# The convolution's input stored as 4-byte words: both halves made in a small buffer and copied to their strided place by ScalarE

## Chip, cores and metric

The kernel runs on one core of a Trainium2 chip. The metric is device time in microseconds of one execution; the median of three runs stands for a version. The profile is of one execution.

## The reference, cut to what matters

For `x` of shape (4, 2048, 512) the block computes, in float32:

```python
x = x + 0.5 * ffn(layernorm(x))      # ffn: FFT over channels, complex matrix, inverse FFT, + bias
x = x + attn(layernorm(x))           # with, inside attn(x):
    h = layernorm(x, norm1_w, norm1_b)
    K = mix @ exp(-(tau * dt)[:, None] * t[None, :])
    h2 = causal_convolution(h over time, K) + D * h     # written with FFTs of length 2T
    x = x + h2
    g = gelu(layernorm(x, norm2_w, norm2_b) @ fc1_w.T + fc1_b)
    x = x + g @ fc2_w.T + fc2_b
x = x + 0.5 * ffn(layernorm(x))
```

Matrix products are made with float16 pairs: a float32 value is scaled and split into a high half (its rounding to float16) and a low half (what is left, in float16), and three products of halves are summed.

## The kernel before

The 8192 rows are 64 tiles of 128 rows; four tiles are a group, and 16 tiles are one of the four batches. After a preparation (constants, the FFT filter as one 512x512 matrix, the convolution's taps) there are three stages.

**First stage**, `each_tile`: one slot per tile on every engine, each engine running its own list in order. The engines' work on different tiles is shifted by fixed lags, written in the code as `Tile(g, quad, q, j, d)`: in slot s an engine works on tile s + d. In a slot:
- TensorE transposes tile s + 1 (L1410) and multiplies tile s by the filter matrix (L1418, 12 matmuls, and a bias matmul, L1425).
- ScalarE rounds the transposed tile s + 1 to its high half (L686), normalizes tile s + 2 (L692), writes the high half of the convolution's input of tile s - 8 (L704), and normalizes tile s - 6 into the small ring `uring` of four tiles (L711, `u_norm`).
- VectorE adds the product to tile s - 1 (L1095), makes the low half of the transposed tile s + 1 (L1049), takes statistics (L1103, L926, L913, and short instructions on 128x4 coefficients: L919, L937, L1027 to L1043), and writes the low half of the convolution's input of tile s - 8 (L1057, `u_low_part`).
- GpSimd multiplies tile s - 7 in `uring` by the norm's weights and adds its bias (L553, L556, `weigh`), and makes three vectors of powers per group (L525).
- The SP queue loads and stores the tiles of `x`.

For the last seven tiles (`DRAIN`) VectorE takes over work of GpSimd (L1068, L1071, `drained`; for the last group the multiplication stays with GpSimd, L549).

The halves of the convolution's input lie in `u_all`, in the order block of 128 channels, half, channel, tile: for one tile and one half, the 512 channels of a partition are 2-byte elements 128 bytes apart. The 64 tiles of one channel and half are neighbours, because TensorE reads them as the moving operand.

**Second stage**, the convolution: 64 blocks of eight channels. For each, TensorE makes the tiles' states (L1463, `states`, 3 matmuls of 512 columns), the part inside a tile (L1472, `inside`, 24 matmuls of 64 columns with the taps as stationary operand) and the part that comes from earlier tiles (L1481, `between`). VectorE scans the states (L1150), GpSimd scales them (L589), ScalarE and VectorE split them (L726, L1157), ScalarE writes the result to a staging area (L732, words of 4 bytes, 512 bytes apart). The SP queue loads the taps block by block (`load_taps`, L408, two transfers for each, four buffers in `taps`). `uring` occupies the taps' buffers 2 and 3, and the transposed tiles (`zt`) buffer 1, so taps for 0 and 1 are loaded when TensorE has done the last tile's product, those for 2 and 3 when the input is split.

**Third stage**: the second layer norm, the two products of the MLP (L1546, L1567) and the second FFT filter, group by group.

Of the kernel before, what the change touches and what calls it, by code (L numbers as in the profile page):

```python
# [38 lines left out]
GT = 4  # L39
# [3 lines left out]
OC = 8  # L43
# [18 lines left out]
def build(nc, x, wr, wi, ffn_bias, fc1t, fc2t, fc1b, fc2b, n1w, n1b, n2w, n2b, dskip, mixt, log_tau, log_dt,  # L62
# [8 lines left out]
    with ExitStack() as ctx:  # L71
# [52 lines left out]
        u_all = area(REG, 4 * REG).bitcast(F16).rearrange("p (b s c t) -> p b s c t", b=BLOCKS, s=2, c=BLK)  # L124
        u_flat = area(REG, 4 * REG).bitcast(F16)
# [63 lines left out]
        def scale(i):  # L189
# [33 lines left out]
                                                     ("u_norm", "u_weighted", "u_done", "u_high", "u_low")]  # L223
        last_weighted, drain_weighted, u_drained = [sem(n) for n in ("last_weighted", "drain_weighted", "u_drained")]
# [26 lines left out]
        def each_group(eng, step):  # L251

            step(0, 0, 0)
            step(1, 0, 1)
            with eng.Fori(1, PAIRS - 1) as pair:
                step(2 * pair, pair, 0)
                step(2 * pair + 1, pair, 1)
            step(GROUPS - 2, PAIRS - 1, 0)
            step(GROUPS - 1, PAIRS - 1, 1)

# [66 lines left out]
        def _(sp):  # L327
# [83 lines left out]
            sp.wait_ge(ffn_psum, TILES)  # L411
            load_taps(0)
            load_taps(1)
            sp.wait_ge(u_high, TILES)
            sp.wait_ge(u_low, TILES)
# [221 lines left out]
        def _(act):  # L637
# [42 lines left out]

            def slot(g, quad, q, j):
# [7 lines left out]
                if t.real:  # L689
                    act.wait_ge(x_coef, t.g + 1)  # L690
                    at_least(act, zt_psum, t.n - 3)
                    act.activation(ring[:, t.j, :], xbuf[t.q][:, t.j, :], ACT.Identity,  # L692
                                   scale=va[:, X_RSTD[t.q % 2], t.j:t.j + 1],
                                   bias=va[:, X_SHIFT[t.q % 2], t.j:t.j + 1]).then_inc(z_ready, 1)
                t = Tile(g, quad, q, j, -8)
                if t.real:
                    if isinstance(t.n, int) and t.n == 0:
                        act.wait_ge(fc1_stored, 16)
                        act.wait_ge(b1n_stored, 16)
                    if in_drain(t.n):  # L700
                        act.wait_ge(u_drained, t.n - DRAIN + 1)
                    else:
                        act.wait_ge(u_done, t.n + 1)
                    act.activation(u_all[:, :, 0, :, bass.ds(t.n, 1)],  # L704
                                   uring[:, t.j, :].rearrange("p (b c o) -> p b c o", b=BLOCKS, o=1), ACT.Copy)\
                       .then_inc(u_high, 1)
# [10 lines left out]
            each_tile(act, slot)  # L717

# [100 lines left out]
        def _(dve):  # L819
# [233 lines left out]
            def u_low_part(t):  # L1053
                if t.real:
                    dve.wait_ge(u_high, t.n + 1)
                    at = bass.ds(t.n, 1)
                    dve.tensor_tensor(u_all[:, :, 1, :, at],  # L1057
                                      uring[:, t.j, :].rearrange("p (b c o) -> p b c o", b=BLOCKS, o=1),
                                      u_all[:, :, 0, :, at], ALU.subtract).then_inc(u_low, 1)
# [84 lines left out]
            firsts = state_parts[:, :, :].rearrange("p i (c t) -> p i c t", t=PER_BATCH)[:, :, :, 0:1]  # L1144
            dve.memset(firsts, 0.0).then_inc(state_zero, 1)
# [206 lines left out]
        def _(pe):  # L1352
# [98 lines left out]
            per_block = BLK // OC  # L1451

            def u_part(o, part, channel, n):

                blk, place = divmod(o, per_block)
                at = ((blk * 2 + part) * BLK + place * OC + channel) * TILES
                return u_flat[:, at:at + n]
# [27 lines left out]
            pe.wait_ge(u_high, TILES)  # L1485
            pe.wait_ge(u_low, TILES)
# [125 lines left out]
```

## Time and profile before

| | |
|---|---|
| median of 3 runs | 2264.78 us (2264.18 to 2265.57) |
| profiled execution | 2266.64 us, span 2264.9 us |
| busy: TensorE matmul | 2054.4 us (91%) |
| busy: VectorE | 1334.3 us (59%) |
| busy: ScalarE | 766.9 us (34%) |
| busy: GpSimd | 596.4 us (26%) |
| mean granted TensorE clock | 0.959 |

The span is the time from the first to the last instruction. Busy times are unions over the whole span, so an engine that is busy all the time in one stage and little in others has a small share here. The granted clock is a share of 2.4 GHz; its two levels are 1.2 and 2.4 GHz. In a timeline a record can run past the start of the next one on the same engine, so the time that an instruction holds its engine is read from start to start.

### The profile page before, as it was taken

To read this page: it belongs to the slowest core of one execution; us is meant where nothing else is said; L and a number is where in the kernel's file an instruction comes from. 1 tells how busy PE (TensorE), PEld (TensorE's weight loads), DVE (VectorE), ACT (ScalarE), POOL (GpSimd) and SP (SyncE) were. 2 spreads that over 40 slices of the span, in tenths; PEclk is the share of its full clock that TensorE was granted. 3 is DMA by queue.
4 is the path that set the end of the run, shared out by engine and by line. 5 is a ranking of instruction groups with operands and counts; after the bars stand their busy time and mean duration, and the time that the engine had idled before them with its cause. 6 is when DMAs were issued, how large, how long until landed. Compare 5 with 4: busy or idle time off the path is not lost.

```text
span 2264.9 us, 28385 instructions
## 1 busy us (share of the span) xinstructions
PE 2054.4 (91%) x10640; PEld 1034.3 (46%) x10640; DVE 1334.3 (59%) x2099; ACT 766.9 (34%) x939; POOL 596.4 (26%) x416
## 2 busy tenths in 40 slices
PE   7976766639887999999999999999999999999998
PEld 6433323227663444444444444444444444444443
DVE  4899999987787273562726436273562726537242
ACT  1476676756563131221312213031230312213020
POOL 0177777755442021120201102021120211202001
PEclk9988898869897999999999999999999999999999
DMA  6243222138894001101011010101101011010000
GB/s 233 98 177 153 74 88 97 38 88 237 256 274 132 20 30 45 38 19 38 20 56 38 20 38 19 49 28 36 38 19 38 19 56 38 19 38 19 19 19 19
DMA packets 96119, 157.45 MB, mean 70 GB/s; under 512 B 7426, under 2 KB 41730, under 8 KB 95235
## 3 DMA queue, kind: packets, MB, share of 16 engines
q1 hardware_dynamic: 96004, 155.77, 20.9%
q8 instruction: 91, 1.49, 0.3%
q14 instruction: 24, 0.20, 0.0%
HBM read 100.69 MB, written 63.41 MB: 72 GB/s over the span
## 4 chain that ended last, share of the span: by engine, by line
PE 76%; DVE 8%; POOL 5%; issue 5%; ACT 2%; DMA 1%; SPq 1%; DVEq 0%; POOLq 0%; ACTq 0%
PE psum L1546 29%; PE psum L1567 29%; PE psum L1418 9%; PE psum L1410 3%; POOL taps L556 2%; DVE arena L1057 2%; PE psum L1472 2%; POOL taps L553 2%; POOL va L525 1%; ACT arena L704 1%; PE psum L1381 1%; PE psum L1463 1%; DVE ring L1150 1%; PE psum L1392 1%; PE psum L1399 1%
## 5 line engine op out<-in xcount | busy, mean ns | idle before, releaser
L1546 PE MATMUL psum<-arena 128*128 128x512 f16 x3072 | 678.3, 380 | 1.6 <-DVE arena L1267 1.5
L1567 PE MATMUL psum<-arena 128*128 128x512 f16 x3072 | 665.6, 379 | 0.0
L799 ACT ACTIVATE arena<-psum,b1p,sc 128x512 f32<-128x512 f32 x256 | 199.5, 779 | 1037.4 <-PE psum L1546 1037.4
L1567 PEld LDWEIGHTS psum<-arena 128*128 128x128 f16 x3072 | 300.6, 98 | 362.3
L1546 PEld LDWEIGHTS psum<-arena 128*128 128x128 f16 x3072 | 300.9, 98 | 353.4 <-issue 7.5
L525 POOL TENSOR_TENSOR va<-va,mhalf 128x4 f32<-128x4 f32 x80 | 108.8, 1364 | 1295.6 <-DVE va L919 1244.3
L1334 DVE SCALAR_TENSOR_TENSOR arena<-psum,sc,arena 128x512 f32<-128x512 f32 x64 | 48.1, 751 | 579.4 <-PE psum L1567 579.4
L1418 PE MATMUL psum<-m_parts,taps 128*128 128x512 f16 x768 | 211.3, 434 | 95.5 <-DVE taps L1049 79.5
L1311 DVE SCALAR_TENSOR_TENSOR arena<-arena,sc 128x512 f16<-128x512 f32 x256 | 243.8, 952 | 9.1
L1308 DVE TENSOR_SCALAR arena<-arena,sc 128x512 f16<-128x512 f32 x256 | 140.3, 548 | 107.6 <-ACT arena L799 107.3
L1057 DVE TENSOR_TENSOR arena<-taps,arena 128x512 f16<-128x512 f32 (+1 forms) x64 | 166.8, 2608 | 26.8 <-ACT arena L704 26.5
L1418 PE MATMUL psum<-m_parts,arena 128*128 128x512 f16 x768 | 177.8, 382 | 1.4 <-ACT arena L786 1.4
L704 ACT ACTIVATE arena<-taps 128x512 f16<-128x512 f32 (+1 forms) x64 | 165.2, 2589 | 36.0 <-POOL taps L556 24.6
L1418 PEld LDWEIGHTS psum<-m_parts,taps 128*128 128x128 f16 x768 | 79.5, 108 | 205.8 <-issue 132.5
L612 POOL TENSOR_TENSOR arena<-arena,b1s 128x512 f32<-128x512 f32 x64 | 92.6, 1448 | 114.5 <-DVE arena L1261 114.5
L1472 PEld LDWEIGHTS psum<-arena,taps 128*128 128x128 f16 x1536 | 105.6, 166 | 19.9 <-DMA taps<-taps_copies 7.9
L1418 PEld LDWEIGHTS psum<-m_parts,arena 128*128 128x128 f16 x768 | 75.6, 99 | 80.7 <-issue 2.8
L589 POOL TENSOR_TENSOR ring<-ring,mix_s 128x512 f32<-128x512 f32 x64 | 89.2, 1395 | 88.2 <-DVE ring L1150 79.8
L1472 PE MATMUL psum<-arena,taps 128*128 128x64 f16 x1536 | 104.3, 226 | 5.3 <-DMA taps<-taps_copies 5.3
L622 POOL TENSOR_TENSOR arena<-arena,half_bias 128x512 f32<-128x512 f32 x60 | 90.2, 1503 | 63.5 <-ACT ring L781 63.5
L732 ACT ACTIVATE arena<-psum,sc 128x512 f32 (+1 forms) x64 | 77.6, 1212 | 66.2 <-PE psum L1481 66.1
L556 POOL TENSOR_TENSOR taps<-taps,b1s 128x512 f32<-128x512 f32 x57 | 98.2, 1723 | 4.5
(157 smaller groups left out, 1844.0 us busy)
## 6 DMA issues: line engine op xcount, KB each, us to landing
arena<-in_x SPq DMA_DIRECT2D x16, 1024.0 KB, 9.9
x_scratch<-arena SPq DMA_DIRECT2D x16, 1024.0 KB, 4.5
taps<-taps_copies SPq DMA_DIRECT2D x64, 256.0 KB, 3.9
y_scratch<-arena SPq DMA_DIRECT2D x32, 512.0 KB, 6.2
arena<-y_scratch SPq DMA_DIRECT2D x15, 1024.0 KB, 7.1
arena<-x_scratch SPq DMA_DIRECT2D x15, 1024.0 KB, 5.5
out<-arena SPq DMA_DIRECT2D x15, 1024.0 KB, 5.1
taps<-taps_copies SPq DMA_DIRECT2D x64, 128.0 KB, 4.6
```

Source lines behind the costliest of these rows:

```text
L525: pool.tensor_tensor(dst, src, mhalf[:, :], ALU.pow).then_inc(done, 1)
L556: pool.tensor_tensor(uring[:, t.j, :], uring[:, t.j, :], b1s[:, :], ALU.add).then_inc(u_done, 1)
L612: pool.tensor_tensor(rbuf[par][:, j, :], rbuf[par][:, j, :], fc2_bias, ALU.add)\
L704: act.activation(u_all[:, :, 0, :, bass.ds(t.n, 1)], uring[:, t.j, :].rearrange("p (b c o) -> p b c o", b=BLOCKS, o=1), ACT.Copy)\
L799: act.activation(h32[:, hc % 4, :], bank(hc % 2), ACT.Gelu, scale=scale(C_W1), bias=b1p[:, hc:hc + 1])\
L1057: dve.tensor_tensor(u_all[:, :, 1, :, at], uring[:, t.j, :].rearrange("p (b c o) -> p b c o", b=BLOCKS, o=1), u_all[:, :, 0, :, at], ALU.s ...
L1308: dve.tensor_scalar(hid[:, 0, hc, :], h32[:, hc % 4, :], scale(S_H), None, ALU.mult)\
L1311: dve.scalar_tensor_tensor(out=hid[:, 1, hc, :], in0=h32[:, hc % 4, :], scalar=scale(S_H), in1=hid[:, 0, hc, :], op0=ALU.mult, op1=ALU.sub ...
L1418: last = pe.matmul(dst, act_parts[:, a, k, :], m_parts[:, b, k, :], start=(n == 0), stop=(n == 3 * KC - 1 and not bias))
L1472: pe.matmul(bank(4 + i)[:, c * TILES:(c + 1) * TILES], taps[:, i, :, a, c], u_part(o, b, c, TILES), start=(c == 0 and n == 0), stop=False, ...
L1546: last = pe.matmul(bank(hc % 2), w1_sb[:, a, k, hc * P:(hc + 1) * P], gt[:, b, k, :], start=(n == 0), stop=(n == 3 * KC - 1))
L1567: last = pe.matmul(bank(4 + j % 2), hid[:, a, hc, j * P:(j + 1) * P], w2_sb[:, b, hc, :], start=(n == 0), stop=(n == 3 * HC - 1))
```

## The change

The two halves of an element are kept side by side in one 4-byte word: the order in `u_pairs` is block of channels, channel, tile, word. VectorE and ScalarE no longer write the halves to that place. ScalarE writes the high half of a tile into the upper 2 bytes of the words of a small dense buffer of 512 words (`high_half`), VectorE the low half into the lower 2 bytes (`low_half`), and one slot later ScalarE copies the 512 words, as float32, to their place (`pair_up`). There are two such buffers, `pairs`: one in `state_parts`, one in the second half of the first taps buffer. The last tile's copy follows the last slot. TensorE reads a half as every second 2-byte element (`u_part`). All that waited for `u_high` and `u_low` of all tiles waits for `u_paired` now, but for GpSimd's memset of the taps (L580); the taps of block 0 are loaded behind that wait, those of block 1 ahead of it; the zeroing of the states' first columns waits for it too.

```diff
--- before.py
+++ after.py
@@ -121,8 +121,9 @@
         bias_rows = taps_flat[:, C:C + P].bitcast(BF16)
         bias_rest = taps_flat[:, 2 * C:4 * C].bitcast(F32)
         uring = taps_flat[:, 2 * one_block:4 * one_block].bitcast(F32).rearrange("p (r c) -> p r c", r=GT)
-        u_all = area(REG, 4 * REG).bitcast(F16).rearrange("p (b s c t) -> p b s c t", b=BLOCKS, s=2, c=BLK)
-        u_flat = area(REG, 4 * REG).bitcast(F16)
+        u_pairs = area(REG, 4 * REG).rearrange("p (b c t) -> p b c t", b=BLOCKS, c=BLK)
+        u_flat = area(REG, 4 * REG).bitcast(F16).rearrange("p (n s) -> p s n", s=2)
+        pairs = [state_parts[:, :, :].rearrange("p i c -> p (i c)"), taps_flat[:, 2 * C:4 * C]]
 
 
         taken = [REG]
@@ -221,6 +222,7 @@
         v_var0, v_var, v_rstd, u_coef = sem("v_var0"), sem("v_var"), sem("v_rstd"), sem("u_coef")
         u_norm, u_weighted, u_done, u_high, u_low = [sem(n) for n in
                                                      ("u_norm", "u_weighted", "u_done", "u_high", "u_low")]
+        u_paired = sem("u_paired")
         last_weighted, drain_weighted, u_drained = [sem(n) for n in ("last_weighted", "drain_weighted", "u_drained")]
 
         taps_loaded = [sem(f"taps_loaded{i}") for i in range(4)]
@@ -257,6 +259,12 @@
                 step(2 * pair + 1, pair, 1)
             step(GROUPS - 2, PAIRS - 1, 0)
             step(GROUPS - 1, PAIRS - 1, 1)
+
+        def low_half(j):
+            return pairs[j % 2].rearrange("p (c s) -> p s c", s=2)[:, 0, :]
+
+        def high_half(j):
+            return pairs[j % 2].rearrange("p (c s) -> p s c", s=2)[:, 1, :]
 
         def is_first(g):
             return isinstance(g, int) and g == 0
@@ -409,10 +417,9 @@
 
             sp.wait_ge(taps_copied, 16 * 4)
             sp.wait_ge(ffn_psum, TILES)
+            load_taps(1)
+            sp.wait_ge(u_paired, TILES)
             load_taps(0)
-            load_taps(1)
-            sp.wait_ge(u_high, TILES)
-            sp.wait_ge(u_low, TILES)
             load_taps(2)
             load_taps(3)
             sp.dma_start(fc2_bias, broadcast_rows(fc2b, C)).then_inc(fc2b_loaded, 16)
@@ -678,6 +685,15 @@
             m_even(3)
 
 
+            def pair_up(t):
+                if isinstance(t.n, int) and t.n == 0:
+                    act.wait_ge(fc1_stored, 16)
+                    act.wait_ge(b1n_stored, 16)
+                act.wait_ge(u_low, t.n + 1)
+                act.activation(u_pairs[:, :, :, bass.ds(t.n, 1)],
+                               pairs[t.j % 2].bitcast(F32).rearrange("p (b c o) -> p b c o", b=BLOCKS, o=1),
+                               ACT.Copy).then_inc(u_paired, 1)
+
             def slot(g, quad, q, j):
                 t = Tile(g, quad, q, j, 1)
                 if t.real:
@@ -692,18 +708,17 @@
                     act.activation(ring[:, t.j, :], xbuf[t.q][:, t.j, :], ACT.Identity,
                                    scale=va[:, X_RSTD[t.q % 2], t.j:t.j + 1],
                                    bias=va[:, X_SHIFT[t.q % 2], t.j:t.j + 1]).then_inc(z_ready, 1)
+                t = Tile(g, quad, q, j, -9)
+                if t.real:
+                    pair_up(t)
                 t = Tile(g, quad, q, j, -8)
                 if t.real:
-                    if isinstance(t.n, int) and t.n == 0:
-                        act.wait_ge(fc1_stored, 16)
-                        act.wait_ge(b1n_stored, 16)
                     if in_drain(t.n):
                         act.wait_ge(u_drained, t.n - DRAIN + 1)
                     else:
                         act.wait_ge(u_done, t.n + 1)
-                    act.activation(u_all[:, :, 0, :, bass.ds(t.n, 1)],
-                                   uring[:, t.j, :].rearrange("p (b c o) -> p b c o", b=BLOCKS, o=1), ACT.Copy)\
-                       .then_inc(u_high, 1)
+                    at_least(act, u_paired, t.n - 1)
+                    act.activation(high_half(t.j), uring[:, t.j, :], ACT.Copy).then_inc(u_high, 1)
                 t = Tile(g, quad, q, j, -6)
                 if t.real:
                     act.wait_ge(u_coef, t.g + 1)
@@ -715,6 +730,7 @@
                     act.activation(b1n_row.rearrange("o (b n) -> o b n", b=4), psum[0:1, 4:8, :], ACT.Copy)\
                        .then_inc(prep_a, 1)
             each_tile(act, slot)
+            pair_up(Tile(GROUPS - 1, QUADS - 1, 3, GT - 1, 0))
 
 
             def state_part(o, i):
@@ -1053,10 +1069,8 @@
             def u_low_part(t):
                 if t.real:
                     dve.wait_ge(u_high, t.n + 1)
-                    at = bass.ds(t.n, 1)
-                    dve.tensor_tensor(u_all[:, :, 1, :, at],
-                                      uring[:, t.j, :].rearrange("p (b c o) -> p b c o", b=BLOCKS, o=1),
-                                      u_all[:, :, 0, :, at], ALU.subtract).then_inc(u_low, 1)
+                    dve.tensor_tensor(low_half(t.j), uring[:, t.j, :], high_half(t.j), ALU.subtract)\
+                       .then_inc(u_low, 1)
 
             def drained(t):
 
@@ -1142,6 +1156,7 @@
 
 
             firsts = state_parts[:, :, :].rearrange("p i (c t) -> p i c t", t=PER_BATCH)[:, :, :, 0:1]
+            dve.wait_ge(u_paired, TILES)
             dve.memset(firsts, 0.0).then_inc(state_zero, 1)
 
             def scan(o, i):
@@ -1448,13 +1463,10 @@
             each_tile(pe, slot)
 
 
-            per_block = BLK // OC
-
             def u_part(o, part, channel, n):
 
-                blk, place = divmod(o, per_block)
-                at = ((blk * 2 + part) * BLK + place * OC + channel) * TILES
-                return u_flat[:, at:at + n]
+                at = (o * OC + channel) * TILES
+                return u_flat[:, 1 - part, at:at + n]
 
             def states(o, i):
 
@@ -1482,8 +1494,7 @@
                                      stop=(part == 1), skip_group_check=True)
                 last.then_inc(y_psum, 1)
 
-            pe.wait_ge(u_high, TILES)
-            pe.wait_ge(u_low, TILES)
+            pe.wait_ge(u_paired, TILES)
             for o in range(3):
                 states(o, o)
```

## Rows read from the trace of the kernel before

**Rows 1.** Windows: us, busy us of PE, PEld, DVE, ACT, POOL, clock, DMA, GB/s.

```profile
...
300.00:350.00 50.00, 32.64 (x137) 14.66 (x138) 46.50 (x79) 34.35 (x32) 37.62 (x24) 0.90 0.23 84
...
500.00:520.00 20.00, 20.00 (x232) 15.79 (x231) 14.71 (x17) 12.92 (x16) 11.07 (x8) 1.00 0.57 153
...
```

**Rows 2.** Timeline of TensorE, early slots: start, duration, line, what.

```profile
110.94 2.75 PE L1418 MATMUL psum<-m_parts,taps 128*128 128x512 f16 x12
...
114.18 2.75 PE L1418 MATMUL psum<-m_parts,taps 128*128 128x512 f16 x12
```

**Rows 3.** Timeline of VectorE, one group of the first stage.

```profile
326.43 2.54 DVE L1057 TENSOR_TENSOR arena<-taps,arena 128x512 f32 x1
328.60 0.88 DVE L1095 SCALAR_TENSOR_TENSOR arena<-psum,sc,arena 128x512 f32<-128x512 f32 x1
329.42 0.66 DVE L1049 TENSOR_TENSOR taps<-psum,taps 128x512 f16<-128x512 f32 x1
330.01 0.67 DVE L1103 BATCH_NORM_STATS2 bn<-arena 128x6 f32<-128x512 f32 x1
332.43 2.62 DVE L1057 TENSOR_TENSOR arena<-taps,arena 128x512 f32 x1 [1.75 <-ACT arena L704]
...
344.84 1.23 DVE L1031 TENSOR_TENSOR va<-va 128x4 f32<-128x4 f32 x1
...
351.08 2.55 DVE L1057 TENSOR_TENSOR arena<-taps,arena 128x512 f32 x1
```

**Rows 4.** Timeline of VectorE, an early group.

```profile
107.50 0.16 DVE L1031 TENSOR_TENSOR va<-va 128x4 f32<-128x4 f32 x1
```

**Rows 5.** Timeline of ScalarE, one slot of that group.

```profile
331.74 0.95 ACT L711 ACTIVATE taps<-arena,ubias,va 128x512 f32<-128x512 f32 x1
332.56 0.60 ACT L686 ACTIVATE taps<-psum 128x512 f16<-128x512 f32 x1
333.03 0.83 ACT L692 ACTIVATE ring<-arena,va 128x512 f32<-128x512 f32 x1
333.74 2.59 ACT L704 ACTIVATE arena<-taps 128x512 f32 x1
335.80 0.95 ACT L711 ACTIVATE taps<-arena,ubias,va 128x512 f32<-128x512 f32 x1
```

**Rows 6.** Timeline of GpSimd in the same group.

```profile
326.49 3.12 POOL L556 TENSOR_TENSOR taps<-taps,b1s 128x512 f32<-128x512 f32 x1
...
344.79 1.27 POOL L556 TENSOR_TENSOR taps<-taps,b1s 128x512 f32<-128x512 f32 x1
348.81 1.02 POOL L525 TENSOR_TENSOR va<-va,mhalf 128x4 f32<-128x4 f32 x1 [2.75 <-DVE va L1036]
```

**Rows 7.** Timeline of ScalarE in the convolution.

```profile
495.06 1.23 ACT L732 ACTIVATE arena<-psum,sc 128x512 f32<-128x512 f32 x1 [0.71 <-PE psum L1481]
496.05 0.63 ACT L726 ACTIVATE state_parts<-ring 128x480 f16<-128x480 f32 x1
```

**Rows 8.** Timeline of VectorE at the end of the first stage.

```profile
453.30 0.92 DVE L1095 SCALAR_TENSOR_TENSOR arena<-psum,sc,arena 128x512 f32<-128x512 f32 x1
...
463.73 0.16 DVE L1043 TENSOR_TENSOR ubias<-beta,va 128x4 f32<-128x4 f32 x1
...
483.37 4.99 DVE L1057 TENSOR_TENSOR arena<-taps,arena 128x512 f16<-128x512 f32 x2 [1.95 <-ACT arena L704]
```

**Rows 9.** Timeline of the SP queue, around the convolution's start.

```profile
490.90 0.58 SPq L418 DMA_DIRECT2D b1s<-in_fc2b  x1
```

**Rows 10.** DMA issues of 440:520: KB each, median us to landing.

```profile
taps<-taps_copies SPq DMA_DIRECT2D x14, 256.0 KB, 3.3
```

**Rows 11.** Timeline of TensorE in the convolution.

```profile
488.51 4.08 PE L1463 MATMUL psum<-arena,to_state 128*128 128x512 f16 x12 [41.27 <-DVE arena L1057]
...
505.01 0.81 PE L1463 MATMUL psum<-arena,to_state 128*128 128x512 f16 x3
505.66 1.62 PE L1472 MATMUL psum<-arena,taps 128*128 128x64 f16 x24
```

## The prediction

> **What bounds the kernel now.** I read the page's slices and the table of windows first, to cut the run into stages, then the timelines of the four engines over one period of the first stage, and last the chain at that stage's end. TensorE is busy 91% of the run, but not evenly. In the window 300:350 of the first stage VectorE is busy 46.50 of 50 us, TensorE 32.64; in the convolution's window 500:520 TensorE is busy for all 20 us [rows 1]. So the change, which takes work from VectorE and rearranges ScalarE's in the first stage, can pay there, while in the convolution it can only cost.
>
> The first stage is a pipeline of slots, one tile each. Without the convolution's input a slot takes 114.18 - 110.94 = 3.24 us, TensorE's own pace [rows 2]. With it a group of four slots runs from 326.43 to 351.08, 24.65 us, or 6.16 a slot [rows 3]. In that group VectorE stood idle once, for 1.75 us, waiting for ScalarE's L704. The subtraction L1057 holds VectorE from 326.43 until its next instruction at 328.60, 2.17 us; the four of the group hold it 2.17 to 2.24, together 8.8. The rest is 24.65 - 8.8 - 1.75 = 14.1 us. VectorE therefore sets the pace. ScalarE has slack: its four operations of a slot follow each other from 331.74 to 335.80 in 4.06 us, of which L704 holds 2.06, although its record says 2.59 (its end overlaps the next) [rows 5].
>
> VectorE and GpSimd also delay each other. L1031 works on four elements and takes 0.16 us at 107.50, when GpSimd is idle [rows 4], but 1.23 at 344.84 [rows 3], beside GpSimd's L556 of 344.79 [rows 6]. That L556 takes 1.27 us, the one of 326.49, across an L1057, 3.12 [rows 6].
>
> **What a strided element costs.** L704 and L1057 write 512 2-byte elements 128 bytes apart, at 2.5 to 2.6 us [rows 3, 5]. The dense write of the same size, L1049, takes 0.66 and lets the next instruction start after 0.59 [rows 3]; ScalarE's dense L686 takes 0.60 [rows 5]. The new copy writes 4-byte elements 256 bytes apart. The nearest row is L732, 512 4-byte elements 512 bytes apart: 1.23 us recorded, the next instruction 496.05 - 495.06 = 0.99 later [rows 7]. I take 1.0 of engine time and 1.2 of latency; the bounds are 0.5 (dense L686's spacing) and 2.06 (L704's). I prefer L732 because it has the element size, the engine and a scattered destination.
>
> The Trainium skill, Advanced Engine Details and Errata, section SBUF Cachelines, speaks against that choice: full speed needs at least two hits on a 16-byte line, so a word alone on its line would be as slow as a half word alone. L732 disagrees, at 1.23 against 2.59 for equally isolated elements, so the row decides; by the rule the new copy would hold ScalarE 2.06 and the sum would be the third case below.
>
> The two halves now go to 2-byte places 4 bytes apart in a small buffer. No row has that spacing. It lies between the dense 0.6 and the 2.2 of elements far apart. I take 0.6, since neighbours stay close together as in the dense rows; 2.2 stays as the bound.
>
> **The steady slots.** By the lags in the code slots 8 to 63 carry both kinds of work: 56 slots, 14 groups. Per group of VectorE:
> - the other work, delays by GpSimd included: 14.1, unchanged;
> - four subtractions at 0.59: 2.4, which gives 16.5;
> - new waits of the now short subtraction for GpSimd: none at best, a whole GpSimd operation, 1.27, at worst, so 0 to 5.1. GpSimd has eight operations of 1.27 and three powers of 1.02 [rows 6], 13.2 us of some 18, about three quarters of the time; a wait is then half an operation three times in four, and four of them make 1.9;
> - idle time: it was 1.75; I keep 1.0 (0 to 1.75).
>
> That is 19.4 us, 5.2 less than now; the ends are 16.5 and 23.4, so 1.3 to 8.1 less. Fourteen groups give 73 us (18 to 114).
>
> Is another engine late next? ScalarE's slot is 4.06 - 2.06 + 0.6 + 1.0 = 3.6, or 14.4 a group; GpSimd 13.2, plus 2.4 if each subtraction holds it up; TensorE four times 3.24, 13.0, if its clock is granted (0.90 on the average of window 300:350 now [rows 1]). None exceeds 19.4. The new copy waits for the subtraction of the slot before, and high, u_norm and everything behind it on ScalarE wait with it. But after the high half ScalarE first does u_norm, L686 and L692 (0.82 + 0.47 + 0.71 = 2.0 us [rows 5]), and the subtraction needs 0.66, or 1.9 with a whole wait for GpSimd: covered. Were that cover gone, the loop high, subtraction, copy would still be 0.6 + 1.9 + 1.2 = 3.7 us a slot, below 4.85. Storing the first tile's halves moves the wait for the weight store one slot later; that store is past by then and costs nothing (if not, the slot waits as long as before).
>
> **The drain.** The last tile's sum is at 453.30, the coefficients of the last group are ready at 463.73 + 0.16, the last subtraction ends at 483.37 + 4.99 = 488.36 [rows 8]: 10.6 and 24.5 us. In the first part I take off two subtractions of 1.6 us each, and 1.5 more since the sum itself stood behind one: 4.7. The second part, walked through in ScalarE's order with u_norm 0.9, GpSimd 1.27, VectorE's sum 0.7, high 0.6, subtraction 0.7 and copy 1.0 to 1.2: high half of tile 60 at 4, its copy done at 6.5, u_norm of tile 63 at 8, its high half at 12, its subtraction at 12.8, the added last copy at 14. That is 10.5 less. Together 15 (8 to 20).
>
> **The convolution's start.** Here the change only costs. Taps of block 0 are now asked for after the last copy, not while the drain runs. At present four transfers of taps are issued between 488.36 and 490.90, 0.63 us each [rows 9], and land 3.3 us after issue [rows 10]. Two issues and a landing are 4.6 us after the last copy; TensorE is busy with the states until 488.51 + 4.08, that is 4.1 after [rows 11]. So 0.5 us, up to 2 with a slow landing; I take 1. Blocks 2 and 3 come 1.3 us later and are wanted two or more blocks of some 2.5 us after that: hidden. Block 1, asked for earlier, has the whole drain as cover. The memset of the states' first columns waits for the last copy too, 0.1 us beside three blocks of states.
>
> TensorE now reads its moving operand at every second 2-byte place. No row shows this; below nothing is excluded (the same columns are streamed), and above it is half pace. I take none.
>
> **Sum.** -73 - 15 + 1 = -87 us. The profiled execution took 2266.64 us around a span of 2264.9; the median of the runs, 2264.78, is 1.9 lower, and I take the change off that: 2178 us. About 0.2%, or 4.5 us, is what a measurement of this kernel can tell from no change.
>
> **Rivals.**
> - *The close halves are as slow as the far ones* (slower). Then high is 2.59, the subtraction 2.6, the copy adds 1.0, and since ScalarE's copy of a tile stands before the next high half these make one loop of 6.2 plus hand-overs of 0.2: 6.4 against 6.16 a slot, 56 times 0.25 = +14, and some +6 in the drain: 2285. It decides once high and subtraction together pass 4.9 us. For it speaks that both engines have the same slow time, so the place written sets it; against it, that dense 2-byte writes are fast.
> - *The moving operand streams at half pace.* Three state matmuls take 505.66 - 505.01 = 0.65 us a block [rows 11], so 64 blocks cost 41 more. The 24 small ones have 61 ns each for 64 columns (27 by the same pace); doubled to 54 they stay within it. Some blocks wait anyway: +36, 2214. For it speaks only that no row excludes it.
> - *The word copy costs as much as L704.* ScalarE's group is then 4 x 4.66 = 18.6 plus waits for coefficients of some 3, 21.6: 3.0 less a group, 42, and 11 in the drain: 2213.
> - *The lock with GpSimd and the order of the slots eat the rest*: 23.4 a group, 18 + 13 saved, 2235.
>
> **How the numbers follow.** My sum 0.64, slow copy 0.10, half pace 0.10, lost to waits 0.06, slow halves 0.10. The likeliest case alone spans 2145 to 2205. To leave no more than 2 in 10 out the range reaches over the two cases near 2214: 2140 to 2228. Faster takes all but the slow halves, and a little of that case is no change: faster 0.89, same 0.02, slower 0.09.
>
> **What would show it.** Right: subtraction near 0.7 us, high half 0.6 to 0.8, new copy near 1.2, a group of 18 to 21 us, TensorE's clock in the stage at 0.90 or above, 20 to 26 us from the last tile's sum to the first state matmul, and blocks of the convolution still 2.5 us apart. Wrong: a copy of 2.5 with ScalarE never idle; halves above 2 us; or three state matmuls in 1.3 us.

## The result, and the profile after

The changed kernel takes 2192.11 us (median; 2191.94 to 2192.15) against 2265.18 us before on the same chip: ratio 0.9676, 95% interval 0.9657 to 0.9695. The sum had said 2178 us. Its profiled execution took 2192.15 us, of which the span is 2190.4. (One execution of the changed kernel, 2453.3 us, and one of the last experiment, 9229 us, were disturbed; they stand in no ratio, and without them the medians are 2192.08 and 2166.79 us.)

First the table of windows after, of the stretches that answer to [rows 1]:

```profile
300.00:350.00 50.00, 38.23 (x189) 18.31 (x187) 46.83 (x108) 39.01 (x56) 39.29 (x31) 1.00 0.33 119
440.00:460.00 20.00, 20.00 (x224) 15.31 (x223) 14.29 (x17) 12.41 (x16) 11.33 (x8) 1.00 0.56 154
```

VectorE is as busy as before (46.83 of 50 us), but it runs 108 instructions in that time, not 79. It still sets the pace, at a higher rate. TensorE's granted clock in this window is 1.00, where it was 0.90. The convolution's window has TensorE busy throughout, as before. One group on VectorE, which answers to [rows 3]:

```profile
301.11 1.32 DVE L1072 TENSOR_TENSOR taps<-taps 128x512 f16<-128x512 f32 x1 [0.98 <-ACT taps L721]
302.31 1.27 DVE L942 BATCH_NORM_STATS2 bn<-arena 128x6 f32<-128x512 f32 x2
...
307.13 0.73 DVE L1072 TENSOR_TENSOR state_parts<-taps,state_parts 128x512 f16<-128x512 f32 x1
307.76 0.15 DVE L935 TENSOR_SCALAR va<-mv 128x4 f32<-128x4 f32 x1
...
312.36 0.72 DVE L1072 TENSOR_TENSOR taps<-taps 128x512 f16<-128x512 f32 x1
312.98 0.15 DVE L1052 TENSOR_SCALAR va<-va 128x4 f32<-128x4 f32 x1
...
315.49 0.74 DVE L1072 TENSOR_TENSOR state_parts<-taps,state_parts 128x512 f16<-128x512 f32 x1
316.12 0.74 DVE L1109 SCALAR_TENSOR_TENSOR arena<-psum,sc,arena 128x512 f32<-128x512 f32 x1
...
319.21 1.30 DVE L1072 TENSOR_TENSOR taps<-taps 128x512 f16<-128x512 f32 x1 [0.99 <-ACT taps L721]
```

From 301.11 to 319.21 a group takes 18.10 us; it took 24.65. The four subtractions hold VectorE 1.20, 0.63, 0.62 and 0.63 us (start to start of the next), together 3.08 where it was 8.8. Its only idle time is 0.98 us. The rest, 18.10 - 3.08 - 0.98 = 14.04, is what it was. ScalarE's slot, which answers to [rows 5]:

```profile
300.30 0.78 ACT L721 ACTIVATE taps<-taps 128x512 f16<-128x512 f32 x1
300.94 0.80 ACT L726 ACTIVATE taps<-arena,ubias,va 128x512 f32<-128x512 f32 x1
301.64 0.58 ACT L702 ACTIVATE taps<-psum 128x512 f16<-128x512 f32 x1
302.11 0.81 ACT L708 ACTIVATE ring<-arena,va 128x512 f32<-128x512 f32 x1
302.82 1.10 ACT L693 ACTIVATE arena<-taps 128x512 f32 x1
303.71 0.79 ACT L721 ACTIVATE state_parts<-taps 128x512 f16<-128x512 f32 x1
...
307.99 1.09 ACT L693 ACTIVATE arena<-state_parts 128x512 f32 x1 [1.65 <-DVE state_parts L1072]
```

The high half (L721) records 0.78 where its strided predecessor had 2.59, and the new word copy (L693) 1.10, of which it holds ScalarE 303.71 - 302.82 = 0.89. The copy of the next slot, at 307.99, waits 1.65 us for VectorE's subtraction. TensorE at the start of the convolution, which answers to [rows 11]:

```profile
413.47 4.43 PE L1475 MATMUL psum<-arena,to_state 128*128 128x512 f16 x12 [27.15 <-ACT arena L693]
...
419.85 0.84 PE L1475 MATMUL psum<-arena,to_state 128*128 128x512 f16 x3
420.53 1.63 PE L1484 MATMUL psum<-arena,taps 128*128 128x64 f16 x24
```

Three state matmuls with the strided moving operand take 420.53 - 419.85 = 0.68 us a block, against 0.65.

To see where along the run the 73 us came from, a clock that ticks once a group serves best: SP's store of x1 (x_scratch), issued when a group's sums are done. SP's queue before:

```profile
114.92 0.38 SPq L371 DMA_DIRECT2D x_scratch<-arena  x1
...
213.97 0.40 SPq L371 DMA_DIRECT2D x_scratch<-arena  x1
...
409.65 44.96 SPq L371 DMA_DIRECT2D x_scratch<-arena  x3
```

and after:

```profile
115.06 0.38 SPq L379 DMA_DIRECT2D x_scratch<-arena  x1
...
214.22 0.40 SPq L379 DMA_DIRECT2D x_scratch<-arena  x1
...
358.44 30.60 SPq L379 DMA_DIRECT2D x_scratch<-arena  x3
```

Read the differences. From the first of these stores to the second stand four groups: 99.05 us before, 99.16 after. **The first four groups gained nothing.** Then eight groups: 195.68 before, 144.22 after, 6.4 us less in each. The last line of each stands for three stores, with two groups between the first and the last of them: 44.6 us before (409.65 to 454.24), 30.2 after (358.44 to 388.66), 14.4 less. That makes 4 + 8 + 2 = 14 groups. From the last store to the first state matmul it is 34.27 before [rows 11] and 24.81 after, 9.5 less. The convolution and what follows are as long as they were (192.3 and 192.4 us to its end). Sum: 0 + 51.5 + 14.4 + 9.5 = 75 us of gain in the profiled spans, whose difference is 74.5.

Why the first four gained nothing shows in the chain of waits there, and in VectorE's waits in 100:220:

```profile
121.42 16.14 DMA arena<-in_x
145.59 16.75 DMA arena<-in_x
```

```profile
DVE bn L942 <- DMA arena<-in_x: 26.2, 4, 6.8
```

Once a group the statistics of a tile (L942) wait for the load of x, 26.2 us in four waits. By the code the load is asked for only two slots ahead of its use, and it takes some 16.5 us to land here. In the later groups the loads land in time, and no such wait is left. That was the state to be explained.

### The profile page after: what moved, and what is told of

It reads as the page before. It is cut to its first block, busy times and chain, and to the rows that moved or that the text cites. A ratio compares the mean times of both kernels' runs of the same rounds, so it can differ in the third digit from the quotient of the medians.

```text
span 2190.4 us, 28479 instructions
## 1 busy us (share of the span) xinstructions
PE 2030.6 (93%) x10640; PEld 1027.0 (47%) x10640; DVE 1236.5 (56%) x2099; ACT 719.1 (33%) x1003; POOL 539.0 (25%) x416
## 4 chain that ended last, share of the span: by engine, by line
PE 80%; DVE 7%; DMA 4%; issue 4%; ACT 2%; POOL 1%; SPq 1%; DVEq 0%; ACTq 0%; POOLq 0%
PE psum L1557 30%; PE psum L1578 30%; PE psum L1433 9%; DMA arena<-in_x 3%; PE psum L1425 3%; PE psum L1484 2%; PE psum L1396 1%; PE psum L1475 1%; DVE ring L1165 1%; DVE arena L1109 1%; DVE bn L942 1%; PE psum L1493 1%; DVE bn L1117 1%; PE psum L1407 1%; PE psum L1414 1%
## 5 line engine op out<-in xcount | busy, mean ns | idle before, releaser
L532 POOL TENSOR_TENSOR va<-va,mhalf 128x4 f32<-128x4 f32 x80 | 90.8, 1138 | 1285.7 <-DVE va L935 1262.7
L1349 DVE SCALAR_TENSOR_TENSOR arena<-psum,sc,arena 128x512 f32<-128x512 f32 x64 | 48.1, 751 | 581.1 <-PE psum L1578 581.1
L1433 PE MATMUL psum<-m_parts,taps 128*128 128x512 f16 x768 | 183.6, 390 | 69.7 <-DVE taps L1065 69.6
L1433 PEld LDWEIGHTS psum<-m_parts,taps 128*128 128x128 f16 x768 | 74.3, 100 | 158.7 <-issue 86.7
L1425 PE MATMUL psum<-ident,ring 128*128 128x128 f32 x512 | 79.4, 279 | 8.8 <-ACT ring L797 4.4
L1165 DVE TENSOR_TENSOR_SCAN ring<-carry,psum 128x512 f32<-128x512 f32 x64 | 77.6, 1214 | 15.3 <-PE psum L1475 15.0
L1299 DVE SCALAR_TENSOR_TENSOR arena<-psum,sc,arena 128x512 f32<-128x512 f32 x64 | 48.1, 751 | 66.5 <-PE psum L1433 66.5
```

The source lines that it names most:

```text
L532: pool.tensor_tensor(dst, src, mhalf[:, :], ALU.pow).then_inc(done, 1)
L1165: dve.tensor_tensor_scan(ring[:, i, :], carry[:, :], bank(i), 0.0, ALU.mult, ALU.add)\
L1425: last = pe.transpose(dst[:, k * P:(k + 1) * P], src[:, k * P:(k + 1) * P], ident[:, :])
L1433: last = pe.matmul(dst, act_parts[:, a, k, :], m_parts[:, b, k, :], start=(n == 0), stop=(n == 3 * KC - 1 and not bias))
```

## The experiments

**1. The copies of the taps moved to the end of the stage.** Behind the stores of the first four groups SP also issues four copies of 2 MB within DRAM (taps_copies<-taps_scratch). They share the DMA engines with the loads of x. In the kernel after:

```
             store(0, 0, 0)
-            copy_taps(0)
             for g in range(1, 4):
                 store(g, 0, g)
                 load(g, 0, g)
-                copy_taps(g)
...
             store(GROUPS - 4, QUADS - 1, 0)
             load(GROUPS - 4, QUADS - 1, 0)
+            copy_taps(0)
             for q in range(1, 4):
                 store(GROUPS - 4 + q, QUADS - 1, q)
+                copy_taps(q)
```

> The changed kernel, with the four copies of the taps issued behind the last load of x instead of in the first four groups. Theory (the copies delay the loads of x, and VectorE waits for x in four groups): those four groups go from 24.5 to 25.1 us to about 18.1 like the others, 4 x 6.6 = 26 us less than the changed kernel's 2192, about 2166; no idle time of VectorE for x is left. Rival (something else holds the early groups, such as the store of the first weights or TensorE at its lower clock): 2187 to 2192.

Measured: 2191.69 us (2190.58 to 2194.9), ratio to before 0.9669 [0.9653, 0.9685]: no gain. The rival's number came, but not for its reason: the DMA issues of 100:215, first after and then this run (KB each, median us to landing), show that the copies did delay the loads:

```profile
arena<-in_x SPq DMA_DIRECT2D x4, 1024.0 KB, 16.6
```

```profile
arena<-in_x SPq DMA_DIRECT2D x6, 1024.0 KB, 5.0
```

The groups now take 18.0 us from the start (six loads of x in the window, not four), and the states are reached at 388.7 us, 24.8 earlier. The waits in 360:420 of this run show where that went:

```profile
PE psum L1484 <- DMA taps<-taps_copies: 25.2, 1, 25.2
```

The copies, issued from 322.20 on, have to end before the first taps are loaded, and these loads are issued only at 412.33. So the mechanism is shown, and in their new place the copies take back the whole gain.

**2. The same move in the kernel before.**

> The kernel before, with the four copies of the taps moved in the same way. Theory (before the change VectorE's long subtraction set the pace and hid the loads): no change, 2263 to 2267, groups of 24.5 us throughout. Rival (the copies cost the early groups of the kernel before as well): up to 26 us less, and then this move and not the change would explain part of it.

Measured: 2266.12 us, ratio 0.9993 [0.9983, 1.0003]. With the copies where they were, the loads of x of the kernel before took 18.1 us from issue to landing (median, 100:215), and at 24.5 us a group they were in time, but only just. One of them, and the first instruction that reads it:

```profile
144.14 0.38 SPq L378 DMA_DIRECT2D arena<-in_x  x1
```

```profile
162.19 1.29 DVE L926 BATCH_NORM_STATS2 bn<-arena 128x6 f32<-128x512 f32 x2
```

That is 18.05 us after the issue; this load landed 18.0 us after it, and each of the other three early loads within 0.2 us of its first use. So the early groups had no slack left to give, which is why they gained nothing. The copies became the limit through the change. Before, they cost little: the three groups from the third store to the sixth take 74.2 us with the copies in place, 73.6 with them moved.

**3. The new layout without the buffer and the copy.** Both halves are written straight to their places, 2-byte elements 256 bytes apart:

```
+        u_halves = area(REG, 4 * REG).bitcast(F16).rearrange("p (c t s) -> p s c t", t=TILES, s=2)
...
-                    act.activation(high_half(t.j), uring[:, t.j, :], ACT.Copy).then_inc(u_high, 1)
+                    act.activation(u_halves[:, 1, :, bass.ds(t.n, 1)], uring[:, t.j, :].unsqueeze(2),
+                                   ACT.Copy).then_inc(u_high, 1)
...
-                    dve.tensor_tensor(low_half(t.j), uring[:, t.j, :], high_half(t.j), ALU.subtract)\
-                       .then_inc(u_low, 1)
+                    dve.tensor_tensor(u_halves[:, 0, :, at], uring[:, t.j, :].unsqueeze(2),
+                                      u_halves[:, 1, :, at], ALU.subtract).then_inc(u_low, 1)
```

> The layout of the changed kernel without the small buffers and without the copy: ScalarE and VectorE write the 2-byte halves straight to the words, 256 bytes apart. Theory (the 2-byte size of a lone element sets the price): both writes take 2.5 to 2.6 us as before, a group 24 to 25 us, total 2258 to 2270. Rival (the spacing of 128 bytes sets it): both writes take 1.1 to 1.3 us, a group 18 to 20 us, total 2185 to 2200.

Measured, one execution: 2280.19 us, above both ranges. The two writes by line in 260:360 (busy us, mean ns of one):

```profile
L712 ACT ACTIVATE arena<-taps 128x512 f32 x16 | 43.0, 2686 | 7.1 <-POOL taps L564 7.1
...
L1064 DVE TENSOR_TENSOR arena<-taps,arena 128x512 f32 x17 | 47.0, 2762 | 7.3 <-ACT arena L712 7.2
```

2.69 and 2.76 us for 512 elements, a little more than at 128 bytes [rows 3, 5]. The layout alone brings nothing; at this spacing the write of whole words is what pays.

**4. The copy made of half words.** The same bytes to the same places, as 1024 2-byte elements in neighbouring pairs instead of 512 4-byte ones:

```
+        u_halves = area(REG, 4 * REG).bitcast(F16).rearrange("p (c t s) -> p c t s", t=TILES, s=2)
...
-                act.activation(u_pairs[:, :, :, bass.ds(t.n, 1)],
-                               pairs[t.j % 2].bitcast(F32).rearrange("p (b c o) -> p b c o", b=BLOCKS, o=1),
+                act.activation(u_halves[:, :, bass.ds(t.n, 1), :],
+                               pairs[t.j % 2].rearrange("p (c o s) -> p c o s", o=1, s=2),
```

> The changed kernel, but ScalarE's copy moves each word as two 2-byte elements (1024 elements, two neighbours at each place). Theory (each 2-byte element pays by itself): a copy takes about 4.9 us and holds ScalarE 4.4, ScalarE's slot is 7 us, a group 28 us, total 2300 to 2320. Rival (a second element at the same place is nearly free, so that the change of place is what costs): a copy takes 1.4 to 3.0 us, total 2195 to 2230.

Measured, one execution: 2191.09 us. The copy by line in 260:360 of this run and of after:

```profile
L694 ACT ACTIVATE arena<-taps 128x1024 f16 (+1 forms) x12 | 13.1, 1095 | 7.5 <-DVE taps L1073 7.5
```

```profile
L693 ACT ACTIVATE arena<-taps 128x512 f32 (+1 forms) x12 | 13.1, 1091 | 7.5 <-DVE taps L1072 7.5
```

Equal, with twice the elements. My theory, that each 2-byte element pays for itself, fell; its rival's direction was right and its price too high. At places this far apart, one that gets its whole word costs some 1.1 us per 512, in one element or in two neighbours; one that gets half a word costs 2.6 to 2.8. In the small buffer, 4 bytes apart, half words cost 0.78, so it is not the half word alone. The Trainium skill's rule, which the prediction weighed (Advanced Engine Details and Errata, SBUF Cachelines), asks for two hits on a 16-byte line for full speed. By element these rows agree: two hits a line take 1.07 ns each (1024 in 1.09 us), near the 0.97 of a dense write of 2048 elements on ScalarE (L667 before, 1995 ns), and one hit a line (L693) takes 2.13. What the count of hits does not order is one hit of 4 bytes against one of 2 bytes: 1.09 against 2.69 us (experiment 3).

**5. The word copy moved to the end of the slot.** In ScalarE's slot the word copy (`pair_up`) moves behind the normalization (u_norm), so that the high half no longer queues behind it. The expectation names the edit wrongly: not the halves are made later, but the copy. In those of runs 8, 11 and 12 "the halves made after the u_norm step" is this same edit:

```
-                t = Tile(g, quad, q, j, -9)
-                if t.real:
-                    pair_up(t)
                 t = Tile(g, quad, q, j, -8)
...
                 t = Tile(g, quad, q, j, -6)
...
+                t = Tile(g, quad, q, j, -9)
+                if t.real:
+                    pair_up(t)
```

> The halves of a tile are made after the other ninth step of the slot (the four u_norm subtractions) instead of before it, nothing else. Theory: in the drain the loop of low half, high half, copy and next low half sets the pace, and in the steady groups VectorE does, so this order matters little in the groups (18.0 us stays) and at most some us at the end of the first stage: 2185 to 2192 us. Rival: the u_norm step, when it stands between, delays the word copy of the tile by its 3 us and with it the close of four tiles, so that the groups grow by 0.5 to 2 us: 2200 to 2215 us.

Measured: 2190.30 us (2189.78 to 2190.92), ratio 0.9652 [0.9636, 0.9668], which by itself is not clear of the 0.9676 of the changed kernel; the steady groups stay at 18.0. The end of the stage on VectorE, first after:

```profile
387.90 0.73 DVE L1109 SCALAR_TENSOR_TENSOR arena<-psum,sc,arena 128x512 f32<-128x512 f32 x1
...
396.10 0.16 DVE L1059 TENSOR_TENSOR ubias<-beta,va 128x4 f32<-128x4 f32 x1
...
406.06 0.75 DVE L1072 TENSOR_TENSOR taps<-taps 128x512 f16<-128x512 f32 x1 [1.71 <-ACT taps L721]
...
411.58 0.73 DVE L1072 TENSOR_TENSOR taps<-taps 128x512 f16<-128x512 f32 x1 [1.70 <-ACT taps L721]
```

and this run:

```profile
391.00 0.73 DVE L1109 SCALAR_TENSOR_TENSOR arena<-psum,sc,arena 128x512 f32<-128x512 f32 x1
...
397.89 0.16 DVE L1059 TENSOR_TENSOR ubias<-beta,va 128x4 f32<-128x4 f32 x1
...
410.32 0.73 DVE L1072 TENSOR_TENSOR taps<-taps 128x512 f16<-128x512 f32 x1 [0.51 <-ACT taps L718]
```

The last sum to the first state matmul (413.47, here 412.22) takes 25.6 us after and 21.2 here. Most of these 4.4 us don't come out of the whole here: this execution's setup and first four groups, which wait for x, are 2.8 us longer (the store of 214.22 stands at 217.03).

**6. More work for ScalarE alone.** One dense copy of 512 words into PSUM per slot, which nothing reads, ahead of the word copy:

```
                 act.wait_ge(u_low, t.n + 1)
+                act.activation(bank(6 + t.j % 2), pairs[t.j % 2].bitcast(F32), ACT.Copy)
```

> ScalarE gets one more copy per slot, the 512 dense words of the buffer into PSUM, ahead of the copy to the strided place; VectorE's work is unchanged (the time alone is of interest). Theory: VectorE paces the groups (18.1 us with 1.0 us idle), so about 0.6 us more per slot on ScalarE moves the groups by under 0.5 us: 2190 to 2200 us. Rival: the loop of high half, copy and next low half paces, so that what is added to ScalarE comes out in the time, 2.4 us in each of the ten later groups and as much at the end: 2215 to 2225 us.

Measured: 2198.15 us (2197.22 to 2199.31). The window 260:360, first after and then this run:

```profile
260.00:360.00 100.00, 77.35 (x379) 36.87 (x380) 93.33 (x205) 79.60 (x115) 80.63 (x62) 1.00 0.31 114
```

```profile
260.00:360.00 100.00, 75.55 (x367) 36.32 (x374) 90.33 (x206) 89.63 (x134) 78.79 (x62) 1.00 0.33 115
```

ScalarE goes from 79.60 to 89.63 us of 100, and eight groups still take 144.26 us (215.42 to 359.68), as against 144.22. So what is added to ScalarE does not come out in the groups. VectorE's busy time fell, though, from 93.33 to 90.33. Its subtraction into one of the two buffers tells why: after, it waits 5.9 us in this window for the high half and then takes 1.02 us on the mean; in this run it waits 9.0 us and takes 0.75. It comes later and is no longer held up itself, so part of the added work falls into time that was lost there before. ScalarE had 10% to spare; whether more would fit was not run. The span's 4.8 us are 1.2 by the store of 359.68 (after: 358.44) and 3.6 between it and the first state matmul (418.32): at the end of the stage ScalarE's loop does count.

**7 and 8. The copies early.** Between 42 and 92 us the DMA engines of the kernel after are idle. The copies go there, right behind the store of the taps; in run 8 the word copy stands last in the slot as well, as in 5.

```
                .then_inc(taps_stored, 16)
+            sp.wait_ge(taps_stored, 32)
+            for i in range(4):
+                copy_taps(i)
             sp.wait_ge(prep_v, V["low3"])
             sp.dma_start(w1_dram, wsplit)
```

> The kernel after, with the four copies of the taps in DRAM issued right after the taps are stored, ahead of the first stage's tiles (between 40 and 92 us the 16 DMA engines show a busy share of 0.00), instead of behind the stores of the first four groups. Theory: these copies delay the loads of x (16 to 17 us from issue to landing instead of about 5) and so hold the first four groups at 24.5 to 25.1 us; with them gone, all groups take 18.0 us, and unlike in the run that put them late nothing collides at the end: 24 to 26 us less, 2165 to 2170 us. Rival: the early part of the stage is held by something else as well (the setup's own matmuls and VectorE work up to about 107 us), or the early copies hold up the store of w1: 2180 to 2192 us.

> The two edits together: the copies of the taps early, and the halves made after the u_norm step. Theory: the gains add, 2160 to 2168 us. Rival: the order of the slot costs in the groups, once they all run at VectorE's pace, 0.5 us or more in each of 14: 2175 us or more.

Measured: 2179.55 us (2177.56 to 2181.61), ratio 0.9604 [0.9588, 0.962], and 2174.46 us (2174.19 to 2175.79), ratio 0.9584 [0.9568, 0.96]. That is about half of what was expected of 7; the order of the slot adds its 5 us, all of it behind the last store of x1, which stands at 377 us in both. In run 7 the DMA share and SP's waits tell why:

```profile
42.00:52.00 10.00, 10.00 (x48) 8.71 (x47) 8.61 (x11) 0.87 (x3) 0.00 (x0) 1.00 0.27 104
```

```profile
SPq L377 <- DMA b1n_scratch<-arena: 24.8, 1, 24.8
```

The four copies run at a share of 0.27 and 104 GB/s, last until about 132 us, and the small store of b1n, for which SP waits before it stores the first sums, stands behind them for 25 us. Of 16 engines a share of 0.27 is about four.

**9 to 11. The copies in other rows.** Runs 9 (early), 10 (in the old place) and 11 (early, and the word copy last in the slot), each copy as 4 x 64 rows of 8160 bytes:

```
-                sp.dma_start(taps_dram[i * some:(i + 1) * some, :],
-                             bass.AP(tensor=taps_one.tensor, offset=0, ap=[[0, some], [1, size]]))\
+                sp.dma_start(taps_dram[i * some:(i + 1) * some, :].rearrange("a (o n) -> a o n", o=OBLOCKS),
+                             bass.AP(tensor=taps_one.tensor, offset=0,
+                                     ap=[[0, some], [size // OBLOCKS, OBLOCKS], [1, size // OBLOCKS]]))\
```

> The early copies once more, each written as 256 rows of 8160 bytes in place of 4 rows of 522,240 bytes; the same bytes, places and issues. In the run with the early copies the four of them moved 8 MB at about 104 GB/s with a DMA share of 0.25 from 42 us to about 130 us, and the small store of b1n waited 25.1 us behind them. Theory: the long rows make them slow (few DMA engines at a time); in short rows they run at several hundred GB/s and are done before 70 us, the store of b1n lands in 1 to 4 us, and the whole 24 to 26 us come out: 2165 to 2170 us. Rival: the copy within DRAM itself is that slow, whatever its rows: 2177 to 2182 us, as with the long rows.

> The kernel after with its copies where they were, behind the stores of the first four groups, only written in rows of 8160 bytes. Theory: each copy of 2 MB takes about 5 us in place of more than 20, the loads of x land within 6 to 11 us, and the first four groups come down to 18 to 20 us: 2166 to 2178 us. Rival: as before it, with loads of 16 to 17 us: 2190 to 2194 us.

> Copies early and in rows of 8160 bytes, and the halves made after the u_norm step. Theory: 5 us less than with the copies alone, as 2174.5 stood to 2179.6 us with long rows: 2160 to 2166 us. Rival: the store of b1n still waits for the copies: 2172 to 2176 us.

Measured: 2179.48, 2192.50 and 2177.24 us: the rival's numbers in runs 9 and 10, and 1.2 us above the rival's range in run 11. But they tell nothing about rows: between 46 and 92 us the trace of run 9 has 84 packets, 4.96 MB in all, and so has that of run 7. The transfer went out as before, and the loads of x in run 10 land after 16.5 us, as without the edit.

**12. The copies dealt out to all engines.** Run 8, with each copy as a quarter of the taps to all 16 places:

```
+                blocks, row = OBLOCKS // 4, TAPROWS * 2 * OC
+                sp.dma_start(taps_dram[:, i * blocks * row:(i + 1) * blocks * row].rearrange("a (o n) -> o a n", o=blocks),
+                             bass.AP(tensor=taps_one.tensor, offset=i * blocks * row,
+                                     ap=[[row, blocks], [0, COPIES], [1, row]]))\
```

> Copies early and halves after the u_norm step, as in the run of 2174.5 us, with each of the four copies written as a quarter of the taps to all 16 places in turn (16 x 16 rows of 8160 bytes that can't be joined to longer ones; the rows of 8160 bytes of the two runs before left the packets as they were, 84 of 59 KB in 46 us). Theory: with long packets a copy uses a quarter of the DMA engines (share 0.25, 104 GB/s); in packets of 8 KB dealt to all of them the four are done before 70 us, the store of b1n lands in 1 to 4 us in place of 25, and the second group's store comes near 115 us in place of 135: 2158 to 2166 us. Rival: the copy within DRAM is held at about 104 GB/s by something else, or small packets make it no quicker: 2173 to 2180 us.

Measured: 2167.08 us (2164.66 to 2167.38), ratio to before 0.9548 [0.9529, 0.9567], 25 us below the changed kernel and the fastest seen. Windows and SP's waits:

```profile
42.00:52.00 10.00, 10.00 (x48) 8.71 (x47) 8.39 (x11) 1.08 (x4) 0.00 (x0) 1.00 0.80 287
52.00:62.00 10.00, 7.71 (x36) 6.44 (x35) 8.88 (x23) 4.07 (x4) 0.37 (x1) 1.00 0.99 327
```

```profile
SPq L378 <- DMA b1n_scratch<-arena: 1.1, 1, 1.1
```

A share of 0.80 to 0.99 in place of 0.27, the copies done by 72 us, and the store of b1n landed after 1.1. By the Trainium skill (DMA: Bandwidth & Descriptors, the section on why a DMA increments its semaphore by 16) a transfer is spread over as many engines, up to 16, as divide its outermost dimension on both sides. The shares agree: 0.27 with 4 rows outermost, up to 0.99 with 16. The packets became smaller too, 8 KB instead of 59, but by the same windows a busy engine moves no more with them: 104 GB/s over 0.27 of 16 engines is 24 GB/s each, 287 and 327 over 0.80 and 0.99 are 22 and 21. The gain is in the number of busy engines. No run changes the outermost dimension alone.

The groups take 18.1 us from the start. The store that stood at 214.22 stands at 193.20, 21.0 earlier, and 4.3 us come between the last sum and the first state matmul (25.6 to 21.2). The result is 1 us above the expected range: the setup ends later, with the first store at 112.00 and not 106.51. The chain of this run shows where most of that arises:

```profile
61.67 7.25 issue
68.92 1.06 POOL va L532
```

What GpSimd's L532 needs is there at 61.67, yet it starts at 68.92, 7.25 us later; in the kernel after the same gap is 1.5 (59.83 to 61.36). So 5.7 us more are lost there while the copies run. Another 1.8 are late before it (GpSimd's L528 starts at 55.70 and not 53.87), and some 2 are made up later. What L532 waits for the profile doesn't show.

## Why the prediction was right or wrong

- **What sets the pace** was right for ten of the fourteen groups: VectorE, at 93.33 us of 100, with some 1 us of waiting a group; more work for ScalarE does not lengthen them (experiment 6). In the other four the loads of x set it.
- **The prices of the writes** were right. Start to start the high half holds ScalarE 0.64 and the subtraction VectorE 0.63 where nothing delays it (0.6 taken for both; their records say 0.78 and 0.72), the word copy 0.89 (1.0; record 1.10, 1.2 taken). That L732 and not L704 was the row to go by is shown by the word copy itself, and experiments 3 and 4 show what parts the two prices.
- **The steady group** was sized at 19.4 us and took 18.1. Other work, 14.04 (14.1), came as said. So did the idle time, 0.98 (1.0), but the prediction gave no reason for its 1.0: a guess that hit. The subtractions with their new waits were 3.08 and not 4.3: one in four was held up, to 1.20 (it starts at 301.11, inside GpSimd's L563 of 300.54 to 301.81), where the odds of meeting GpSimd had put half an operation on three. The cover for the word copy was not there either: in this group it waits 1.65 and 1.24 us for the subtraction. ScalarE had the room, so that cost the groups nothing that shows.
- **Fourteen such groups** is the step that failed. Four of the 14 stayed at 24.8 us, because the loads of x came late beside the copies of the taps. The prediction asked which engine is late next and left out the transfers. By the 18.1 us the groups were worth 14 x 6.5 = 92 us; 66 came. That the faster group and the four lost ones partly cancel against 73 is luck. The row to look at was in the trace of before: loads that take 18.1 us to land and are read the moment they do (experiment 2). A faster group had to wait for them.
- **The drain** was mis-sized too: said to give 15 us, it gave 9.5. The last sum to the coefficients fell from 10.6 to 8.4 (5.9 said), the rest from 24.5 to 17.2 (14 said). What failed is the walk through ScalarE's order: the word copy, queued ahead of the next high half, waits up to 2 us for the subtraction, and every second subtraction then waits 1.1 to 1.7 for the high half. With the copy behind u_norm that second part takes 14.2 (experiments 5 and 12), so the order is what cost the 3 us.
- **The convolution's start** cost nothing that shows (1 taken): 192.4 us against 192.3. **The moving operand** costs 0.68 against 0.65 a block; 192 state matmuls at 410 ns (mean) in place of 398 are 2.3 us of TensorE's time, and the convolution is no longer for it. Half pace is excluded.
- Of the **rivals** the slow halves, the slow word copy and half pace are excluded by rows. A loss to waits came in another form and smaller than that rival had it (2192 and not 2235): not a lock with GpSimd, but a transfer.

## What to carry to other kernels

A write of half words to places far apart can be made cheap by collecting both halves of a word close together and copying whole words; the extra pass costs less than one half-word write. When the period of a stage falls by a quarter (24.65 to 18.10 us here), ask for each transfer whether it still lands in time at the new pace, and see what shares its DMA engines. Here a copy whose outermost dimension is 4 left most of the DMA engines unused (a share of 0.27), and a later small transfer was held up behind it for 25 us.

## What the runs showed of the hardware

- 512 scattered places of 256 bytes' spacing: 1.09 us when each gets its 4-byte word, as one element or as two neighbours; 2.69 (ScalarE) and 2.76 us (VectorE) when each gets 2 bytes. 2-byte places 4 bytes apart: 0.72 to 0.78.
- A matmul whose moving operand takes every second 2-byte place: 410 ns on the mean for 512 columns, against 398 dense.
- A copy within DRAM: 104 GB/s at a share of 0.27 with an outermost dimension of 4, 287 to 327 GB/s at 0.80 to 0.99 with 16.
